# Attention passes of a graph network: 416 groups written out, ScalarE's table loads ahead of its wait for z

### What is the reference?

```
xl = (x @ W + b).reshape(-1, 2, 64)
s = leaky_relu(xl[dst] + xl[src], 0.2)
logits = einsum('ehf,hf->eh', s, a)
ex = exp(logits - segment_max(logits, dst)[dst])
alpha = ex / segment_sum(ex, dst)[dst]
out = segment_sum(xl[src] * alpha[:, :, None], dst) + (x @ Wr)[:, None, :]
x = elu(out).mean(axis=1)
```

### Which lines change?

TensorE, VectorE, ScalarE (all by `steps`) and SyncE (`loads`) have all 416 groups of a pass written out, so that `n` is a Python number and no longer a register; the loop over the three layers stays. In ScalarE's step, the loads of the count and of the four places for group i + 2 stand ahead of the wait for `z_ready` and the scaled copy, instead of behind them.

```diff
         def steps(eng, l, step):
 
-            for i in range(RING):
-                step(0, i, l)
-            with eng.Fori(1, BODIES - 1) as n:
+            for n in range(BODIES):
                 for i in range(RING):
                     step(n, i, l)
-            for i in range(RING):
-                step(BODIES - 1, i, l)
             for i in range(ADD):
                 step(BODIES, i, l)
...
-                for i in range(RING):
-                    loads(0, i)
-                with sp.Fori(1, BODIES - 1) as n:
+                for n in range(BODIES):
                     for i in range(RING):
                         loads(n, i)
-                for i in range(RING):
-                    loads(BODIES - 1, i)
...
-                def copy_tiles(n, i, l):
+                def look_up(n, i):
 
                     first = n * (RING * GROUP) + i * GROUP
-                    last = count_of(act, e, "need", first + (GROUP - 1), TILE_GROUPS)
-                    ats = places(mybir.EngineType.Activation, first, GROUP)
+                    return count_of(act, e, "need", first + (GROUP - 1), TILE_GROUPS), places(mybir.EngineType.Activation, first, GROUP)
+
+                def copy_tiles(n, i, l, last, ats):
+
                     act.wait_ge(landed, l * TILE_GROUPS + last)
...
+                    if stage(n, i, -2):
+                        last, ats = look_up(n, i + 2)
                     if stage(n, i, 0):
 
                         act.wait_ge(z_ready, g + 1)
...
                     if stage(n, i, -2):
-                        copy_tiles(n, i + 2, l)
+                        copy_tiles(n, i + 2, l, last, ats)
```

More of the change, by code:

```diff
@@ L1083, in step @@
                     if stage(n, i, -2):
-                        copy_tiles(n, i + 2, l)
+                        copy_tiles(n, i + 2, l, last, ats)
                     if stage(n, i, -1):
                         turned_hot(n, i + 1, l)
-                copy_tiles(0, 0, l)
-                copy_tiles(0, 1, l)
+                copy_tiles(0, 0, l, *look_up(0, 0))
+                copy_tiles(0, 1, l, *look_up(0, 1))
                 turned_hot(0, 0, l)
```

### Where does the old version spend its time?

How to read it: one execution, slowest core, us unless ns; L and a number is a source line. 1 busy time by engine, 2 the same in 40 slices (tenths; PEclk the granted TensorE clock), 3 DMA queues, 4 the chain that set the end, 5 groups by cost and what they waited for, 6 DMA issues and landing times. The chain is left out here.

```text
span 9265.3 us, 232290 instructions
## 1 busy us (share of the span) xinstructions
PE 6460.0 (70%) x46814; PEld 5358.8 (58%) x46815; DVE 5751.8 (62%) x19515; ACT 3025.3 (33%) x10154; POOL 5929.2 (64%) x6281
## 2 busy tenths in 40 slices
PE   5788888888678888888867888888883434444443
PEld 2677777777267777777726777777771333333333
DVE  2577777777367777777736777777776333333334
ACT  1444444444244444444424444444442100000000
POOL 0777777775077777767507777776650577777775
PEclk5899999999599999999959999999996655555555
DMA  2334443333044443333304444433333311111111
GB/s 80 107 108 110 109 109 105 106 106 93 27 108 108 109 110 107 106 105 106 91 28 109 109 109 110 108 106 104 105 89 132 129 26 26 26 26 26 26 27 33
DMA packets 1048806, 802.56 MB, mean 87 GB/s; under 512 B 235924, under 2 KB 934628, under 8 KB 1047768
## 3 DMA queue, kind: packets, MB, share of 16 engines
q1 hardware_dynamic: 831300, 428.69, 15.9%
q0 software_dynamic: 200704, 360.13, 15.8%
q10 hardware_dynamic: 15764, 4.80, 0.2%
HBM read 713.71 MB, written 79.13 MB: 86 GB/s over the span
## 5 line engine op out<-in xcount | busy, mean ns | idle before, releaser
L855 POOL DMA_INDIRECT ring<-table,index x4692 | 4437.6, 946 | 2345.7 <-issue 1315.2
L1494 POOL DMA_INDIRECT rows<-rel_table,index x1564 | 1475.7, 944 | 622.5 <-issue 370.3
L1159 DVE TENSOR_TENSOR acc<-acc,bank 128x130 f32 x4992 | 1416.7, 284 | 429.6 <-issue 193.8
L1579 PE MATMUL bank<-rows,hot_r 128*128 x3328 | 816.7, 427 | 1151.0 <-POOLq L1484 1102.7
L1043 ACT ACTIVATE xs<-ring 128x128 f32 x4992 | 1140.5, 297 | 1356.6 <-issue 1136.5
L949 PE MATMUL bank<-msg,ring 128*128 128x130 f32 x9984 | 1455.9, 287 | 87.8 <-DVE acc L1159 82.2
L1579 PEld LDWEIGHTS bank<-rows,hot_r 128*128 128x128 f32 x3328 | 740.6, 327 | 1227.8 <-issue 1227.8
L932 PE MATMUL bank<-zl,slide 128*32 128x128 f32 x9984 | 1350.1, 279 | 0.0
L919 PE MATMUL bank<-hotT,xlw 128*128 128x128 f32 x9984 | 1343.6, 278 | 0.0
L949 PEld LDWEIGHTS bank<-msg,ring 128*128 128x128 f32 x9984 | 1248.0, 194 | 134.3 <-DVE acc L1159 126.2
L1177 DVE TENSOR_TENSOR msg<-ring,bank 128x128 f32<-128x128 f32 x4992 | 1103.7, 283 | 274.3 <-issue 134.9
(11 more groups left out here) (207 smaller groups left out, 4201.0 us busy)
## 6 DMA issues: line engine op xcount, KB each, us to landing
xlw<-table SPq DMA_DIRECT2D x4992, 64.0 KB
ring<-table,index POOLq DMA_INDIRECT x4692
rel_table<-prod SPq DMA_DIRECT2D x98, 512.0 KB, 3.4
rows<-rel_table,index POOLq DMA_INDIRECT x1564
table<-xl SPq DMA_DIRECT2D x147, 128.0 KB, 1.8
mask_in<-masks SPq DMA_DIRECT2D x624, 24.1 KB
link_in<-chains SPq DMA_DIRECT2D x312, 0.5 KB
masks<-mask SPq DMA_DIRECT2D x1, 2509.0 KB
```

The costliest lines, as they stand in the source:

```text
L855: nc.gpsimd.indirect_dma_start(tiles[:, q % RING * GROUP + s, :], None, table, bass.IndirectOffsetOnAxis(ap=index[:, q * GROUP + s:q * GRO ...
L1159: nc.vector.tensor_tensor(a, a, ps_s[s // 2][:, s % 2, :, :].rearrange("p h f -> p (h f)"), ALU.add).then_inc(acc_done, 1)
L1494: nc.gpsimd.indirect_dma_start(rows[:, q % RING * GROUP + s, :], None, rel_table, bass.IndirectOffsetOnAxis(ap=index[:, q * GROUP + s:q * ...
L1579: done = nc.tensor.matmul(ps_s[i % 4][:, s, :], hot[:, i, s, :], rows[:, bass.ds(ats[s], 1), :].rearrange("p a f -> p (a f)"), start=True, ...
```

### What were the times without the change?

| | before |
|---|---|
| time, median of 3 runs (lowest to highest) | 9271.42 us (9268.21 to 9273.28) |
| profiled execution: time, span | 9267.15 us, 9265.3 us |
| instructions in the profile | 232290 |
| TensorE busy | 6460.0 us, 70% |
| GpSimd busy | 5929.2 us, 64% |
| VectorE busy | 5751.8 us, 62% |
| ScalarE busy | 3025.3 us, 33% |
| mean granted TensorE clock | 0.836 of full speed |
| instruction fetches (queue q14) | 8.07 MB |

### What was expected?

The prediction took GpSimd's untouched gathers, one per 1.25 us, to bound the gain: 235 us of its slot waits plus 3 x 18 us at the pass ends make 289 us faster, so 8982 us, range 8900 to 9150.

### Faster or slower?

New time over old: 0.969, so faster.

| | before | after |
|---|---|---|
| median, us | 9270.02 (4 runs, 9268.21 to 9273.28) | 8983.42 (4 runs, 8982.73 to 8984.12) |
| ratio after / before | | 0.969, 95% interval 0.9674 to 0.9707 |
| profiled execution: time, span | 9267.15, 9265.3 us | 8983.36, 8981.3 us |
| instructions in the profile | 232290 | 221554 |

A forecast was written before the change was run, and what follows sets the result against it.

The forecast's parts named there:

- The look-up lies on the ring, and its place is the wait for z: Attention passes: ScalarE's 1.03 us of table loads move into its 1.3 us wait for z; most leaves the ring.
- The ring could run near 4.3 us a group by the moved look-up: Attention passes: the ring of TensorE and ScalarE, near 4.95 us per group of four slots, could run near 4.3 us.
- GpSimd caps the gain: Attention passes: GpSimd, a gather every 1.25 us, is untouched; a faster ring returns only its 267.6 us waits for slots.
- 235 of GpSimd's 267.6 us of waits for a free place in the ring of tiles come back: Three passes: the ring won't keep ahead of GpSimd everywhere, so 235 of its 267.6 us slot waits are won.
- 18 us a pass behind the last gather: End of each pass: some 17 groups remain after the last gather; 10 to 30 us gained, 18 taken, three times.
- Written-out code drops the jumps: Loop heads in the passes: no jump back; VectorE lost 59.1 us to "issue" at its acc additions there.
- Slower by fetching straight code: Passes: 26 rounds of 16 groups fetched afresh stall engines, 0.5 us a group: 624 us, about 9895 us; slower 0.11.

### Why was the prediction right, and which terms were off?

The main cause: in each group of four slots TensorE and ScalarE wait for each other in a ring (z on TensorE, then its scaled copy, the tile copies and hotT on ScalarE, then TensorE's next transposes). ScalarE's table loads, its look-up, left that ring, and its period fell below what GpSimd's gathers take (1564 a pass, 1.25 us each, over 416 groups: 4.70 us a group), which then set the time. With the look-up moved and the loops kept the kernel takes 8979.0 us, the whole of the gain (8983.4 with both parts, 9270.0 before).

- **The look-up lies on the ring, and its place is the wait for z.** Right. Before, ScalarE stood 1136.5 us at "issue" ahead of its tile copies, 1.03 us in most groups; with the loads ahead of the wait for z and every fourth gather left out, 1.6 us of that are left.
- **The ring could run near 4.3 us a group by the moved look-up.** Right. With only the look-up moved and every fourth gather left out, one round of sixteen groups took 70.27 us, 4.39 us a group with its jump in it; with the groups written out too the ring runs at 4.08 us. The same cut saves the kernel before next to nothing (9259.0 us), so against 8210.7 us the ring lost 1048 us over 1248 groups, 0.84 us each: 0.58 by the look-up and 0.26 by writing out. Only 286.6 of the 1048 us could be seen with all gathers in place.
- **GpSimd caps the gain.** Right, and this is why the forecast was near: a gather every 1.25 us (0.945 and a gap of 0.30) is untouched by the change. The kernel after with a quarter of the gathers left out drops by 773 us to 8210.7 us.
- **235 of GpSimd's 267.6 us of waits for a free place in the ring of tiles come back.** Mis-sized. These are 245 waits, each with the gap of 0.30 us that follows every gather in any case: 245 x 0.30 = 73.5 us were no reserve, and 194 us were. All of that came back, not a part of it, and some 12 us more from gaps put down to "issue" that were longer than usual (up to 0.9 us before, 0.4 after). While it gathered GpSimd won 206.2 us, not 235.
- **18 us a pass behind the last gather.** Mis-sized the other way: 73.7 us in three passes, 24.6 each. Before, ScalarE still had nine groups of tiles to copy behind the first pass's last gather; after, three. The two errors, -29 and +20 us, cancel all but 9 us, and 4.6 us of shorter gathers take up half of the rest: that 8982 came within 1.4 us of 8983.4 is luck, as the terms were off by more than that.
- **Written-out code drops the jumps.** True, and with the look-up moved it brings nothing to the measured time: 8979.0 us with the loops, 8983.4 without. The 59.1 us that VectorE lost at the loop's head in one stretch were real stalls, and beneath the gathers writing out is worth 330 us (8540.8 us with loops, 8210.7 without, every fourth gather left out of both). By itself, with the look-up behind the wait, it brought 191 us: GpSimd's waits for free places fell to 39.1 us, but the ends of the passes stayed as long as before. It is a second way to the same floor.
- **Slower by fetching straight code (the prediction's way to lose time).** It did not happen. Fetched instructions rose from 8.07 + 0.87 MB to 6.73 + 6.08 MB on the two queues, and yet the kernel with nothing but the groups written out was 191 us faster. In the kernel after with every fourth gather left out, ten batches of four groups in a row took 16.32 to 16.36 us each, so no stall broke the pace there. What stalls is the jump: VectorE's 193.8 us at "issue" ahead of its acc additions before are 69 gaps of 2.8 us, one for each of 23 jumps back in three passes; 195.3 us stayed with the loops kept, 17.3 with the groups written out. The Trainium skill, "Runtime: NRT & Kernel Launch", section "Instruction fetch mechanics", says that straight code is fetched ahead and its cost mostly hidden, while a taken branch to a target outside the two pages held waits for a fetch. The traces agree as far as they go: 2.8 us at a jump, and none like it at the pace above in straight code. That the gap at the jump is a fetch they do not show.

### What carries over to other kernels?

A producer that is busy or in its fixed gap for 96% of a stretch (GpSimd before the change) may hold nothing up, and still be the floor for every gain elsewhere: count its issues times their pace first, since that bounds what two separate improvements can bring, alone or together. To see whether such a floor is in force, thin the producer's work before and after the change; here the same cut, every fourth gather, was worth about 10 us before and 773 us after. When a wait is to be won back, subtract the gap that each of its occurrences would have anyhow, and add the queue that empties faster at the end of a stage.

### What did the runs show of the hardware?

A loop's round cost more to the whole than the gap at its head on one engine. ScalarE and VectorE each show 2.1 to 3.1 us of "issue" at the head of a round, but where the ring set the time a round was 4.6 us longer than the same groups written out (330 us over 72 rounds). How much of that is the jumps and how much the address arithmetic is open. And ScalarE's look-up gap was shorter with the groups written out: 0.89 us before its tile copies, against 1.03 us with the group number in a register.
